# Making the clamped terms of a table sum on GpSimd instead of ScalarE

## What was changed

The 26 terms go from ScalarE to GpSimd, in the same places of the order. ScalarE made them with a Relu, as |b| - n|a| clamped at zero, so that VectorE added a constant to make up for the shift; GpSimd makes them as VectorE makes its own, by a multiplication with a and a minimum or maximum with b. The constants and the subtractions that belonged to the Relu form go. The number of VectorE's operations stays the same.

```diff
-def step_constant(step, on_act):
-    shift = {p: float(np.float32(SUM_PAIRS[p][4])) if p in on_act else 0.0 for p in range(PAIRS)}
-    return {3: 1.0 + shift[0] + shift[1], 6: -1.0 + shift[3], 7: shift[4], 10: shift[5], 11: shift[6]}[step]
+def step_constant(step):
+    return {3: 1.0, 6: -1.0, 7: 0.0, 10: 0.0, 11: 0.0}[step]
...
-    "term_act": [[None, None, None, None, 112, 115], ...
+    "term_pool": [[None, None, None, None, 112, 115], ...
...
         def wait_chained(eng, k, step):
-            if step in TERM_STEP and TERM_STEP.index(step) in TERMS_ON_ACT[k]:
-                eng.wait_ge(termed, 1 + rank("term_act", k, TERM_STEP.index(step)))
+            if step in TERM_STEP and TERM_STEP.index(step) in TERMS_ON_POOL[k]:
+                eng.wait_ge(termed, 1 + rank("term_pool", k, TERM_STEP.index(step)))
             else:
                 eng.wait_ge(chained, 1 + rank("chain", k, step))
...
-            def term_act(k, p):
...
-                a, b = (abs(v) for v in SUM_PAIRS[p][3:])
-                act.activation(to, chain_counts[:, n % CHAIN_RING, 0:cols], ACT.Relu, bias=b, scale=-a).then_inc(termed, 1)
...
                     to, onto = side[name], term[:, n, 0:cols]
-                    if SUM_PAIRS[p][3] > 0 and p in TERMS_ON_ACT[k]:
-                        op = ALU.subtract
-                    constant = step_constant(step, TERMS_ON_ACT[k])
+                    constant = step_constant(step)
                     if constant == 0 and op == ALU.add:
                         return dve.tensor_tensor(to, to, onto, op)
                     return dve.scalar_tensor_tensor(to, to, constant, onto, op0=ALU.add, op1=op)
...
+            def term_pool(k, p):
+                cols = chunk_cols(CHAIN_LANE[k])
+                n = PAIRS * k + p
+                pool.wait_ge(chain_counted, n + 1)
+                if p == 0 and k:
+                    wait_chained(pool, k - 1, 13)
+                elif p == 1 and k:
+                    wait_chained(pool, k - 1, 11)
+                elif p == 4:
+                    wait_chained(pool, k, 3)
+                elif p == 5:
+                    wait_chained(pool, k, 6)
+                elif p == 6:
+                    wait_chained(pool, k, 7)
+                to = {0: pos[:, 0:cols], 1: term[:, 0, 0:cols], 4: term[:, 0, 0:cols], 5: term[:, 1, 0:cols],
+                      6: term[:, 0, 0:cols]}[p]
+                a, b = SUM_PAIRS[p][3:]
+                pool.tensor_scalar(to, chain_counts[:, n % CHAIN_RING, 0:cols], a, b, ALU.mult, ALU.max if a < 0 else ALU.min)\
+                    .then_inc(termed, 1)
...
             for tick in TICKS:
+                for key in due("term_pool", tick):
+                    term_pool(*key)
                 for key in due("widen", tick):
```

More of the change, by code:

```diff
@@ L94, in mask_sum, with chain_term, chain_sum_of @@
     return total
-def step_constant(step, on_act):
-    shift = {p: float(np.float32(SUM_PAIRS[p][4])) if p in on_act else 0.0 for p in range(PAIRS)}
-    return {3: 1.0 + shift[0] + shift[1], 6: -1.0 + shift[3], 7: shift[4], 10: shift[5], 11: shift[6]}[step]
-def chain_term(p, n, on_act):
+def step_constant(step):
+    return {3: 1.0, 6: -1.0, 7: 0.0, 10: 0.0, 11: 0.0}[step]
+def chain_term(p, n):
     _, _, _, a, b = SUM_PAIRS[p]
[L106 to L116, removed]
+    term = np.float32(n * a)
+    return max(term, np.float32(b)) if a < 0 else min(term, np.float32(b))
+def chain_sum_of(w):
+    t = [chain_term(p, counts_of(w, *SUM_PAIRS[p][1:3])) for p in range(PAIRS)]
+    c = {step: step_constant(step) for step in (3, 6, 7, 10, 11)}
     def plus(a, constant, b):
@@ L232 @@
     "store_x": [143, 660],
-    "term_act": [[None, None, None, None, 112, 115], [None, None, None, None, None, None, 240], [270, 265, None, None,
+    "term_pool": [[None, None, None, None, 112, 115], [None, None, None, None, None, None, 240], [270, 265, None, None,
         293, 314], [402, 396, None, None, None, 446, 465], [None, None, None, None, 540, None, 583], [648, 638, None,
@@ L258 @@
 AT = {name: flat(table) for name, table in AT.items()}
-TERMS_ON_ACT = [sorted(p for j, p in AT["term_act"] if j == k) for k in range(len(CHAIN_LANE))]
-assert all(ulps_off(lambda w: chain_sum_of(w, on_act)) <= 2 for on_act in TERMS_ON_ACT)
+TERMS_ON_POOL = [sorted(p for j, p in AT["term_pool"] if j == k) for k in range(len(CHAIN_LANE))]
 ON = {name: {t: key for key, t in times.items()} for name, times in AT.items()}
@@ L891, in _ @@
                     count_chain(*key)
-                for key in due("term_act", tick):
-                    term_act(*key)
                 for key in due("store_f", tick):
```

## The computation

```python
def nf4_quant_dequant(w):
    flat = w.reshape(-1, 64)
    absmax = jnp.max(jnp.abs(flat), axis=1, keepdims=True)
    normalized = flat / jnp.where(absmax == 0, 1.0, absmax)
    bounds = (NF4_CODE[:-1] + NF4_CODE[1:]) * 0.5
    idx = jnp.searchsorted(bounds, normalized)
    return (NF4_CODE[idx] * absmax).reshape(shape)
...
gate = jnp.einsum('bsd,hd->bsh', x, dq1)
up = jnp.einsum('bsd,hd->bsh', x, dq2)
h = jax.nn.silu(gate) * up
return jnp.einsum('bsh,dh->bsd', h, dq3)
```

## Baseline

| | before |
|---|---|
| time, median of 3 runs | 211.74 us (209.45 to 212.78) |
| the profiled execution's own time | 211.18 us |
| its span, slowest core (all cores) | 209.3 us (206.2 to 209.3) |
| TensorE busy | 200.7 us (96%) |
| VectorE busy | 193.1 us (92%) in 339 instructions |
| ScalarE busy | 191.4 us (91%) in 374 instructions |
| GpSimd busy | 24.8 us (12%) in 30 instructions |

### Its profile

One profiled execution on the slowest core, in us unless ns is written; L12 is line 12 of the kernel. 1 busy time (PEld: TensorE's weight loads), 2 busy tenths in 40 slices (PEclk: granted clock), 3 DMA queues, 4 the chain that ended last, 5 costly groups with the idle time before them and its releaser, 6 DMA issues.

```text
span 209.3 us, 4643 instructions; the slowest of 8 cores (206.2 to 209.3 us)
## 1 busy us (share of the span) xinstructions
PE 200.7 (96%) x1712; PEld 152.5 (73%) x1712; DVE 193.1 (92%) x339; ACT 191.4 (91%) x374; POOL 24.8 (12%) x30
## 2 busy tenths in 40 slices
PE   7759999999999999999999999999999999999994
PEld 7659677547765684666856856657677998899994
DVE  1298979999999999999999999999999999999990
ACT  8089969999999999999999999999999999998941
POOL 1010004101021030030300200704000400000000
PEclk9967999999999999999999999999999999999999
DMA  4899515674997058893727616505000000000001
GB/s 113 257 270 358 210 41 196 276 268 61 329 330 296 0 160 346 233 337 130 281 98 295 257 54 191 211 3 200 0 3 0 3 2 3 0 2 0 3 0 53
DMA packets 7030, 30.71 MB, mean 147 GB/s; under 512 B 992, under 2 KB 1632, under 8 KB 4576
## 3 DMA queue, kind: packets, MB, share of 16 engines
q1 hardware_dynamic: 7008, 30.41, 43.0%
HBM read 30.15 MB, written 0.26 MB: 145 GB/s over the span
## 4 chain that ended last, share of the span: by engine, by line
PE 81%; ACT 10%; DMA 4%; DVE 2%; issue 2%; SPq 0%; ACTq 0%; DVEq 0%
PE code_ps L528 21%; PE proj_ps L572 13%; PE attn_ps L610 10%; PE turn_ps L508 4%; DMA kn_sb<-in_knw 4%; PE attn_ps L681 4%; ACT mask_counts L755 4%; PE proj_ps L666 3%; PE proj_ps L548 3%; PE s_ps L548 3%; PE s_ps L591 3%; PE turn_ps L666 3%; PE s_ps L666 3%; PE s_ps L603 3%; PE code_ps L532 2%; ACT chain_counts L766 2%
## 5 line engine op out<-in xcount | busy, mean ns | idle before, releaser
L528 PEld LDWEIGHTS code_ps<-ident_s,masks 128*128 128x128 f16 x960 | 57.9, 101 | 16.4 <-issue 11.3
L755 ACT ACTIVATE mask_counts<-w_nat 128x1024 int16<-128x1024 f32 (+1 forms) x63 | 63.7, 1050 | 2.2 <-DVE w_nat L946 2.0
L528 PE MATMUL code_ps<-ident_s,masks 128*128 128x128 f16 (+1 forms) x960 | 60.9, 223 | 4.0 <-DVE masks L956 4.0
L766 ACT ACTIVATE chain_counts<-w_nat 128x1024 int16<-128x1024 f32 (+2 forms) x56 | 55.8, 1026 | 0.0
L610 PE MATMUL attn_ps<-slab,ctx_sb 128*128 128x512 f32 x64 | 31.4, 600 | 0.0
L572 PE MATMUL proj_ps<-slab,xT 128*128 128x512 f32 x64 | 31.3, 596 | 0.0
L1211 POOL TENSOR_TENSOR rq<-ssq,minus_half 128x4 f32<-128x4 f32 x10 | 17.1, 1712 | 104.8 <-DVE ssq L1078 86.7
L963 DVE TENSOR_SCALAR masks<-mask_counts 128x1024 int16<-128x1024 int16 (+1 forms) x63 | 25.3, 410 | 0.3 <-PE code_ps L528 0.2
L926 DVE TENSOR_REDUCE safe<-w_nat 128x16 f32<-128x1024 f32 (+2 forms) x17 | 19.8, 1170 | 4.4 <-DMA w_nat<-in_wff 4.4
L1019 DVE SCALAR_TENSOR_TENSOR pos<-pos,term 128x1024 f32<-128x1024 f32 (+2 forms) x19 | 22.0, 1156 | 0.3 <-issue 0.3
L787 ACT ACTIVATE term<-chain_counts 128x1024 f32<-128x1024 int16 (+2 forms) x22 | 22.2, 1018 | 0.0
(11 more groups left out here) (100 smaller groups left out, 318.3 us busy)
## 6 DMA issues: line engine op xcount, KB each, us to landing
slab<-in_slabs SPq DMA_DIRECT2D x19, 1024.0 KB, 6.5
w_nat<-in_wff SPq DMA_DIRECT2D x13, 512.0 KB, 8.1
slab<-in_slabs SPq DMA_DIRECT2D x4, 256.0 KB, 10.0
w_nat<-in_wff SPq DMA_DIRECT2D x2, 480.0 KB, 10.7
w_nat<-in_wff SPq DMA_DIRECT2D x2, 384.0 KB, 7.9
ctx_sb<-in_ctxT SPq DMA_DIRECT2D x1, 256.0 KB, 9.9
x_sb<-in_x SPq DMA_DIRECT2D x1, 256.0 KB, 10.1
out<-slab SPq DMA_DIRECT2D x1, 256.0 KB, 2.0
```

Source lines behind the costliest of these rows:

```text
L528: mm = pe.matmul(code_bank(a, h)[:, k * P:k * P + tile_rows(c)], mask[:, at:at + P], ident_s[:, s, 0:tile_rows(c)], start=(i == 0 and k == ...
L755: act.activation(to, w, ACT.Relu, bias=bias, scale=scale).then_inc(mask_counted, 1)
L766: act.activation(chain_counts[:, n % CHAIN_RING, 0:chunk_cols(c)], chunk_ap(c), ACT.Relu, bias=bias, scale=scale)\
```

## Expected

It took three engines, full together from 60 us to the end, as the bound, with VectorE's path the limit. The sum was 211.7 - 1 + 21 = 231.7 us; it predicted 231 us, between 217 and 246.

## Measured

The kernel now needs 17.1% more time.

The changed kernel takes 246.62 us (median of 4 runs, 245.77 to 247.62), the kernel before 211.82 us beside it: 34.8 us more. The ratio is 1.1715 with a 95% interval of 1.1648 to 1.1782. In some runs, of whatever kernel, the cores of one die have a lower granted clock and take some per cent longer; the ratios leave these runs out, so they are not exactly the quotients of the medians. The slowest core of the profiled execution has a span of 244.0 us (before 209.3).

A forecast was written before the change was run, and what follows sets the result against it.

The forecast's parts named there:

- Three engines are full: From 100 to 200 us VectorE, ScalarE and TensorE are nearly always busy; relieving ScalarE of some 26 us gains at most 1 us.
- A term takes 1.2 us on average: Each of 26 operations moved to GpSimd was estimated at 1.2 us, 31 us together, from a 256-column copy's 0.39 us.
- the stated upper bound of 1.56 us: Upper bound for one term on GpSimd: four times the 0.39 us of its 256-column copy.
- Hand-overs in the last chunk: Longer hand-overs in the last chunk were put at less than 1 us.
- One engine stands still while the other moves data: GpSimd and VectorE were read as excluding each other, since a GpSimd copy beside a VectorE addition took 1 us more.
- two thirds of 31 us: Share of GpSimd's term time put on VectorE's path: 21 us; some VectorE operations (from PSUM, reductions) can run beside it.
- It could end at 210 us: Other side: terms run between count and use without holding VectorE, ScalarE's relief removes waits; within 2% had chance 0.09.

## Review

### Why the prediction had the right direction and fell short in size

The main cause of the slowdown is the length of a term on GpSimd: 3.64 us on average instead of 1.02 us on ScalarE, 26 times, in a fixed order that has room for some 2 us (with half the columns in each term, 2.16 us long, VectorE's idle time was 18.0 us against 16.2). When 26 equally long operations with hardly any data, powers over 16 to 20 columns, stood in the terms' place, the kernel took 239.1 us against 211.4, 27.7 us more, and VectorE's idle time rose from 16.2 to 42.8 us. The second cause is traffic: with 26 spare terms for which nobody waited, the kernel took 230.3 us, 19 us more, with VectorE busy for 208.1 us instead of 193.1. Together they gave 34.8 us, not 47: VectorE's operations became longer by the full 15.2 us, but its idle time rose by 19.5 us only, not by 26.6. That longer operations give a late term more time to arrive would explain it, and is inferred. How much of the time is TensorE's lower clock, which follows its own waits, is open: its busy time grew from 200.7 to 214.4 us at a mean clock of 0.940 instead of 0.984.

- *Three engines are full, so taking 26 us from ScalarE gains at most 1 us.* Nothing measured speaks against it. With ScalarE's work gone and terms of a quarter of the columns the one run that can be compared took 213.2 us, no less than before. (VectorE's stretches from 100 to 200 us were read as 19.69 to 19.94 us; the middle one has 19.98. It changes nothing.)
- *A term takes 1.2 us on average, by GpSimd's copy of 256 columns in 0.39 us.* This is the step that failed. A term of 1024 columns takes 3.64 us with VectorE idle, and 3.64 us is also the mean of the 26 in the changed kernel. The copy was a fair measure of moving: 1024 columns are copied in 1.04 us. But a multiplication brings that to 2.78 us and the minimum or maximum to 3.64 us. Even the stated upper bound of 1.56 us was a bound for a copy. The Trainium skill (GPSIMD Engine Reference, 3.1 Elementwise — side-by-side cycle accounting) has short loop bodies bound by the port at 1.03 cycles per element, at its 1.2 GHz an estimated 0.86 ns, and longer ones by the slots for their operations. The trace agrees on the first, with (1.04 - 0.39) / 768 = 0.85 ns per column for the copy. A term takes about 3.4 ns per column, (3.64 - 1.02) / 768, four times as much; that the slots are what bounds it is not shown.
- *Hand-overs in the last chunk cost less than 1 us.* It failed as a consequence. At 1.2 us the terms would have been nearly as early as ScalarE's, and this would have been nearly true (terms of a quarter of the columns took 1.3 us each, the kernel 213.2 us). At 3.64 us the additions wait 13.2 us directly for terms, ScalarE waits 17.5 us ahead of its counts, and in the chain of waits between 203 and 215 us three terms stand one behind the other. Lateness had no term of its own in the sum, and became its largest.
- *One engine stands still while the other moves data; two thirds of 31 us come onto VectorE's path, 21 us.* The kind was right and the amount near (19 us alone), but by luck, through two errors that cancel: the terms are three times as long, 94.7 us together, and hold VectorE up for a sixth of that, 15.2 us, not for two thirds. A mask of 0.42 us that began 1 us before the end of a term took 1.27 us; an addition in the middle of the same term ran at its usual length; one that began with a term took 2.09 instead of 1.2 us. Beside one term four additions lost 0.84 us, eight integer operations 1.66 us, four reductions nothing. The Trainium skill (SBUF — State Buffer, Who interferes with whom) says that reductions never contend, that two-input operations contend only with GpSimd's reads, and that the one that comes second is blocked for the whole instruction. The trace agrees on the first (four reductions 4.59 us alone, 4.58 us beside a term). On the second no run decides, as every term both reads and writes. For the third the measurement decides: a term holds VectorE off for about 0.9 us, once or twice, out of 3.64 us. That these are the reading at its start and the writing at its end is inferred, from where the lengthened operations lie.
- *It could end at 210 us if terms ran in the slack.* Neither half of the condition held. The slack exists but is shorter than a term: at 2.16 us a term is hardly late, at 3.64 us lateness costs 28 us. And terms do hold VectorE: with half the columns the kernel was 2.4% slower, mostly by 3.9 us of longer operations.
- The forecast was 231 us, 217 to 246; measured were 246.6 us. The term of the sum that was missing is lateness, put under 1 us and 28 us by itself. The range was missed at its upper edge, since the price of a term was taken from another operation and its uncertainty was not carried into the range.

### What to carry to other kernels

Price an operation that moves to GpSimd by the same kind of operation on GpSimd: a copy says what moving data costs, not what arithmetic costs (1.04 against 3.64 us for two steps over 1024 columns). Before giving a step of a chain to a slower engine, compare its new length with the time between its input and its use in the order, not with the new engine's free time: GpSimd was idle for 88% of the span and had room for all 26 terms, yet beyond the slack each further microsecond in a term cost the kernel about one microsecond, each of the 26 times (operations of 4.68 instead of 3.64 us: some 28 us). Count traffic and lateness as two costs that overlap, and test them apart: the same load with nobody waiting for it, and the same wait with no load.

### What the runs showed of the hardware beyond that

- GpSimd's elementwise time goes with the arithmetic steps and not with the type: 1.04 us for a copy of 1024 columns and for a conversion from int16, 2.78 and 2.77 us for a multiplication from f32 and int16.
- The exclusion between GpSimd and VectorE goes both ways and by form: beside four back-to-back additions a term took 4.66 us instead of 3.64, beside integer forms 3.92 and 3.97, beside reductions and PSUM products 3.63.
- TensorE's granted clock was lower where it had stood idle: a mean of 0.94 on the slowest core against 0.984 before. From 180 to 184 us TensorE was busy for 1.06 us, and from 184 to 188 us, fully busy again, it had 0.50, the lower of its two levels (1.2 and 2.4 GHz); from 190 us on it had 1.00. Likewise it was busy for 1.80 of the 4 us from 88 us, and had 0.50 in the 4 us behind them. What this adds to the time was not measured apart.
